# Four cross-attention blocks on eight cores: the one-head layers as two chains of jobs, one per tile of 128 tokens

### Which function is being tuned?

```python
def attention_block(q_in, kv_in, wq, bq, wk, bk, wv, bv, g, b):
    Q = q_in @ wq + bq
    K = kv_in @ wk + bk
    V = kv_in @ wv + bv
    scores = jnp.einsum('bsd,btd->bst', Q, K) * SCALE
    A = jax.nn.softmax(scores, axis=-1)
    out = jnp.einsum('bst,btd->bsd', A, V)
    return layernorm(out + q_in, g, b)
...
```

### What does the change do?

Each job of the one-head layers becomes two, one for each tile t, from the query projection to the store. A chain depends on the other one nowhere: tile t waits for its own turn, norm and bias only. The units of PSUM of scores and turned probabilities change from the pair A, B to the rotating three. The filler matmuls stand ahead of three turns of the first tile only. The loads of ScalarE's function tables move: Gelu's to behind the last turned probabilities of "c", Exp's to behind the second hidden layer.

```diff
-    both7 = [("turn", 7, 0), ("turn", 7, 1)]
-    add(("qd", "m"), "R", [mm(HT), act(HT)], both7)
-    add(("own",), "R", [mm(P, 2.5, False), dve(HT)], both7 + [("kd", 1), ("qd", "m")])
...
+    for t in range(OT):
+        add(("qd", "m", t), "R", [mm(P), act(P)], [("turn", 7, t)])
+        add(("own", t), "R", [mm(P, 1.25, False), dve(P)], [("turn", 7, t), ("kd", t), ("qd", "m", t)])
+        add(("bias", "m", t), None, [pool(P)], [("own", t)])
...
+        for t in range(OT):
...
+            if a != "m":
+                add(("qd", a, t), "R", [mm(P), act(P)], [last[t]])
+            add(("Sd", a, t), "R", [mm(n), dve(n), act(n, 1, 1), ("ACT", 0.1)], [("qd", a, t)] + keys)
+            add(("pt", a, t), "R", [mm(P, 5 if a == "m" else 2.5, False), act(512 if a == "m" else 256)], [("Sd", a, t)])
+            add(("pv", a, t), "R", [mm(D, 4 if a == "m" else 2), dve_sb(P), ("DVE", 0.1 + SEM_HOP)], [("pt", a, t)])
+            if a == "d":
+                add(("store", t), None, [("SP", 0.1)], [("pv", a, t)])
+                continue
+            own_norm(k, t, ("pv", a, t))
+            own_norm(k + 1, t, ("hat", k, t))
...
-        KEPT_BUSY = {("turn", 8, 0): 11, ("turn", 9, 0): 11, ("turn", 10, 0): 8, ("pv", "m"): 1, ("pt", "c"): 2,
-                     ("pv", "c"): 1, ("Sd", "c"): 1, ("pt", "d"): 2, ("pv", "d"): 1, ("Sd", "d"): 1, ("qd", "c"): 1,
-                     ("qd", "d"): 1, ("h1",): 1, ("h2",): 1}
+        KEPT_BUSY = {("turn", 8, 0): 6, ("turn", 9, 0): 6, ("turn", 10, 0): 4}
...
-        TABLE_AFTER = {2: ACT.Gelu, 9: ACT.Gelu, 10: ACT.Exp}
+        TABLE_AFTER = {("pt", "c"): ACT.Gelu, ("h2",): ACT.Exp}
...
+        def act_fetch_for_next(act, job):
+
+            if job[0:-1] in TABLE_AFTER and all(ORDER["ACT"].index(job) >= ORDER["ACT"].index((*job[0:-1], t))
+                                                for t in range(OT)):
+                act_fetch(act, TABLE_AFTER[job[0:-1]])
...
             elif what == "store":
-                await_taken(sp, ("pv", "d"))
-                sp.dma_start(out.rearrange("(t p) d -> p t d", p=P), to[:, :, :]).then_inc(stored, 16)
+                t = job[1]
+                await_taken(sp, ("pv", "d", t))
+                sp.dma_start(out[t * P:(t + 1) * P, :], to[:, t, :]).then_inc(stored, 16)
```

More of the change, by code:

```diff
@@ L266, in plan, with own_norm @@
         add(("vx", a), "R", [mm(D, 2), dve(D, 2)], [("kx", a)])
-    both7 = [("turn", 7, 0), ("turn", 7, 1)]
-    add(("qd", "m"), "R", [mm(HT), act(HT)], both7)
-    add(("own",), "R", [mm(P, 2.5, False), dve(HT)], both7 + [("kd", 1), ("qd", "m")])
-    add(("bias", "m", 0), None, [pool(HT)], [("own",)])
-    last = None
+    def own_norm(k, t, src):
+        add(("stats", k, t), None, [dve(P), dve(10, 2), ("DVE", SEM_HOP), ("POOL", 0.72 + SEM_HOP)], [src])
+        add(("hat", k, t), None, [dve_sb(P, 2), ("DVE", SEM_HOP)], [("stats", k, t)])
+        return ("hat", k, t)
@@ L272, in plan @@
+    last = {}
+    for t in range(OT):
+        add(("qd", "m", t), "R", [mm(P), act(P)], [("turn", 7, t)])
+        add(("own", t), "R", [mm(P, 1.25, False), dve(P)], [("turn", 7, t), ("kd", t), ("qd", "m", t)])
+        add(("bias", "m", t), None, [pool(P)], [("own", t)])
     for a, k in (("m", 6), ("c", 8), ("d", None)):
-        keys = {"m": [("kd", 0), ("kd", 1), ("vd", 0), ("vd", 1), ("own",)], "c": [("kx", "c"), ("vx", "c")],
-                "d": [("kx", "d"), ("vx", "d")]}[a]
         n = T if a == "m" else S
-        if a != "m":
-            add(("qd", a), "R", [mm(HT), act(HT)], [last])
@@ L278, in plan @@
[L278 to L296, removed]
+        for t in range(OT):
+            keys = {"m": [("kd", 0), ("kd", 1), ("vd", 0), ("vd", 1), ("own", t)], "c": [("kx", "c"), ("vx", "c")],
+                    "d": [("kx", "d"), ("vx", "d")]}[a]
+            if a != "m":
[8 more added lines that the diff above has]
+            own_norm(k + 1, t, ("hat", k, t))
+            turn = 8 if a == "m" else 9
+            if a == "m":
+                add(("bias", "c", t), None, [pool(P)], [("hat", k + 1, t)])
+            add(("turn", turn, t), "R", [mm(P, 1.25, False), act(P)], [("hat", k + 1, t)])
+            last[t] = ("turn", turn, t)
+            if a == "c":
+                add(("h1", t), "R", [mm(P), act(P)], [last[t]])
+                add(("h2", t), "R", [mm(D), dve(P), act(P)], [("h1", t)])
+                own_norm(10, t, ("h2", t))
+                add(("turn", 10, t), "R", [mm(P, 1.25, False), act(P)], [("hat", 10, t)])
+                last[t] = ("turn", 10, t)
@@ L559, in four_cross_attention_blocks @@
         hid_half, gate_half, lin_half = (sem(n + "_half") for n in ("hid", "gate", "lin"))
[L560 to L563, removed]
         dmaxed = sem("dmaxed")
@@ L671, in pe_turn @@
                 await_taken(pe, ("ffn", 1, hf))
-            src = xo if k in (8, 9, 10) else half(x if k == 7 else tm, hf)
             ps = claim(pe, job)
+            if k in (8, 9, 10):
+                pe.transpose(ps[:, 0:P], xo[:, hf, :], ident[:, :]).then_inc(fills(job), 1)
+                return
+            src = half(x if k == 7 else tm, hf)
             for t in range(TPH):
@@ L843, in pe_feature_major, with own_columns, own @@
             pe.matmul(ps[:, 0:src.shape[-1]], w, src, start=True, stop=True).then_inc(fills(job), 1)
-        def own_columns(t=None):
-            o, n = (0, T) if t is None else (t * SHARE * P, SHARE * P)
-            return fm[:, o:o + n].rearrange("p (n s) -> p s n", s=SHARE)[:, 0, :]
+        def own_columns(t):
+            return fm[:, t * SHARE * P:(t + 1) * SHARE * P].rearrange("p (n s) -> p s n", s=SHARE)[:, 0, :]
+        def own(t):
+            return slice(t * P, t * P + P)
         def one_head_keys(a):
@@ L853, in pe_one_head_scores @@
         def pe_one_head_scores(pe, job):
-            a = job[1]
-            await_taken(pe, ("qd", a))
+            _, a, t = job
+            await_taken(pe, ("qd", a, t))
             for key in ([("kd", hf) for hf in range(HALVES)] if a == "m" else [("kx", a)]):
@@ L858, in pe_one_head_scores @@
             ps = claim(pe, job)
[L859 to L862, removed]
+            pe.matmul(ps[:, 0:KEYS[a]], qd[:, own(t)], one_head_keys(a)[:, :], start=True, stop=True)\
+              .then_inc(fills(job), 1)
         def pe_turn_probs(pe, job):
-            a = job[1]
@@ L866, in pe_turn_probs @@
-            pe.wait_ge(tile_weighed, nth[("ACT", ("Sd", a))])
+            _, a, t = job
+            await_taken(pe, ("Sd", a, t))
             ps = claim(pe, job)
[L868 to L875, removed]
+            for kt in range(NT if a == "m" else 2):
+                m = P if a == "m" else (P, SB)[kt]
+                mm = pe.transpose(ps[0:m, kt * P:kt * P + P], probs[:, t, kt * P:kt * P + m], ident[:, :])
@@ L877, in pe_one_head_values @@
+            mm.then_inc(fills(job), 1)
         def pe_one_head_values(pe, job):
-            a = job[1]
-            pe.wait_ge(tile_copied, nth[("ACT", ("pt", a))])
+            _, a, t = job
+            await_taken(pe, ("pt", a, t))
             for key in ([("vd", hf) for hf in range(HALVES)] if a == "m" else [("vx", a)]):
                 await_taken(pe, key)
[L882 to L893, removed]
+            o = claim(pe, job)[:, 0:D]
@@ L894, in pe_one_head_values @@
+            if a == "m":
+                for kt in range(NT):
+                    mm = pe.matmul(o, probs_t[:, t, kt, :], vd[:, kt, :], start=(kt == 0), stop=(kt == NT - 1))
+            else:
+                pe.matmul(o, probs_t[:, t, 0, :], vx_a[a][:, :], start=True, stop=False)
+                mm = pe.matmul(o, probs_t[0:SB, t, 1, :], vx_b[a][:, :], start=False, stop=True)
             mm.then_inc(fills(job), 1)
-        KEPT_BUSY = {("turn", 8, 0): 11, ("turn", 9, 0): 11, ("turn", 10, 0): 8, ("pv", "m"): 1, ("pt", "c"): 2,
-                     ("pv", "c"): 1, ("Sd", "c"): 1, ("pt", "d"): 2, ("pv", "d"): 1, ("Sd", "d"): 1, ("qd", "c"): 1,
-                     ("qd", "d"): 1, ("h1",): 1, ("h2",): 1}
+        KEPT_BUSY = {("turn", 8, 0): 6, ("turn", 9, 0): 6, ("turn", 10, 0): 4}
@@ L962, in pe_job @@
             elif what == "own":
-                for hf in range(HALVES):
-                    await_taken(pe, ("turn", 7, hf))
+                t = job[1]
+                await_taken(pe, ("turn", 7, t))
                 ps = claim(pe, job)
-                for t in range(OT):
-                    mm = pe.transpose(ps[:, t * D:(t + 1) * D], own_columns(t), ident[:, :])
-                mm.then_inc(fills(job), 1)
+                pe.transpose(ps[:, 0:D], own_columns(t), ident[:, :]).then_inc(fills(job), 1)
             elif what == "qd":
-                a = job[1]
+                _, a, t = job
                 w = pe_weight(pe, ONE_HEAD[a])
[L973 to L978, removed]
+                await_taken(pe, ("turn", {"m": 7, "c": 8, "d": 10}[a], t))
+                pe_feature_major(pe, job, w, own_columns(t) if a == "m" else fo[:, own(t)])
```

(143 more changed lines are left out.)

### What did one profiled run look like?

One profiled execution on the slowest core, in us unless ns is written; L12 is line 12 of the kernel. 1 busy time (PEld: TensorE's weight loads), 2 busy tenths in 40 slices (PEclk: granted clock), 3 DMA queues, 4 the chain that ended last, 5 costly groups with the idle time before them and its releaser, 6 DMA issues.

```text
span 315.5 us, 5886 instructions; the slowest of 8 cores (313.3 to 315.5 us)
## 1 busy us (share of the span) xinstructions
PE 241.9 (77%) x2082; PEld 132.1 (42%) x2082; DVE 179.6 (57%) x477; ACT 156.4 (50%) x265; POOL 53.1 (17%) x122
## 2 busy tenths in 40 slices
PE   1414499999999673747999999989599878759574
PEld 1313265554554532522343444444243467535232
DVE  6894385666785354289757766357262464351531
ACT  2202046666667943310488877767547454403232
POOL 8950010000002021010110002012011110020100
PEclk9999999999999995595599999999956999996879
DMA  3039798000000134105100000300300000000000
GB/s 112 5 42 134 210 257 264 2 1 4 0 2 3 31 57 127 48 24 153 25 3 0 2 3 0 102 2 20 83 1 2 0 2 1 0 2 0 0 0 17
DMA packets 19938, 13.74 MB, mean 44 GB/s; under 512 B 4237, under 2 KB 19527, under 8 KB 19783
## 3 DMA queue, kind: packets, MB, share of 16 engines
q1 hardware_dynamic: 19287, 12.83, 16.6%
q10 hardware_dynamic: 624, 0.54, 0.6%
HBM read 8.83 MB, written 4.54 MB: 42 GB/s over the span
## 4 chain that ended last, share of the span: by engine, by line
PE 46%; DVE 16%; ACT 11%; DMA 11%; issue 9%; POOL 3%; SPq 2%; POOLq 0%; DVEq 0%; ACTq 0%
PE psum L771 8%; PE psum L801 8%; PE psum L733 5%; DVE mx L1273 4%; DVE parts L1353 4%; ACT E L1086 3%; DMA q_stack<-q_scratch 3%; ACT q_stack L1074 3%; DMA k_scratch<-parts 3%; PE psum L831 3%; DMA k_stack<-k_scratch 3%; PE psum L797 2%; PE psum L725 2%; PE psum L750 2%; PE psum L675 2%
## 5 line engine op out<-in xcount | busy, mean ns | idle before, releaser
L1273 DVE TENSOR_REDUCE mx<-psum 128x2 f32<-128x308 f32 (+5 forms) x176 | 94.0, 583 | 44.0 <-PE psum L729 10.9
L1086 ACT ACTIVATE E<-psum 128x1024 f32<-128x1024 f32 (+1 forms) x72 | 70.1, 976 | 30.5 <-PE psum L771 20.8
L1074 ACT COPY q_stack<-psum 2x512 bf16<-2x512 bf16 x48 | 27.5, 572 | 26.4 <-PE psum L750 25.7
L771 PE MATMUL psum<-q_stack,k_stack 114*128 114x256 bf16 (+1 forms) x224 | 35.9, 271 | 2.6 <-ACT E L1086 1.7
L733 PE MATMUL psum<-k_stack,q_stack 114*128 114x512 bf16 (+3 forms) x96 | 28.7, 338 | 7.8 <-DMA k_stack<-k_scratch 6.7
L801 PE MATMUL psum<-E,v_self 128*9 128x256 f32 (+1 forms) x448 | 32.8, 366 | 0.9 <-ACT acc_s L1094 0.5
L1504 POOL TENSOR_SCALAR nm<-mx 128x8 bf16<-128x8 f32 x24 | 5.7, 239 | 144.6 <-DVE mx L1273 92.1
L771 PEld LDWEIGHTS psum<-q_stack,k_stack 114*128 114x128 bf16 x224 | 20.4, 99 | 16.3 <-issue 4.8
L1033 ACT ACTIVATE fm<-psum,col 128x256 f32<-128x256 f32 x10 | 5.6, 563 | 31.9 <-PE psum L675 31.7
L729 PE MATMUL psum<-k_stack,q_stack 114*128 114x256 bf16 x64 | 14.8, 349 | 6.4 <-DVE mx L1273 2.8
L1492 POOL TENSOR_TENSOR rs<-ve,nhalf 128x2 f32<-128x2 f32 x17 | 12.2, 719 | 43.7 <-DVE ve L1227 43.6
(11 more groups left out here) (166 smaller groups left out, 385.6 us busy)
## 6 DMA issues: line engine op xcount, KB each, us to landing
q_stack<-q_scratch SPq DMA_DIRECT2D x12, 192.0 KB, 3.5
wset<-in_weights SPq DMA_DIRECT2D x1, 1664.0 KB, 15.9
k_stack<-k_scratch SPq DMA_DIRECT2D x8, 192.0 KB, 4.1
q_scratch<-parts SPq DMA_DIRECT2D x6, 192.0 KB, 2.7
bc<-in_bc SPq DMA_DIRECT2D x1, 960.0 KB, 11.1
wset<-in_weights SPq DMA_DIRECT2D x1, 832.0 KB, 8.2
q_scratch<-parts SPq DMA_DIRECT2D x6, 128.0 KB, 2.3
k_scratch<-parts SPq DMA_DIRECT2D x4, 192.0 KB, 3.4
```

The costliest lines, as they stand in the source:

```text
L771: mm = pe.matmul(ps[:, j * HT:j * HT + HT - q0], k, q, start=True, stop=not masked)
L1074: i = act.copy(q_stack[r:r + NEG, HALVES * a + hf, 4 * g + r // TILE_ROWS:4 * g + 4:2, :], ps.bitcast(BF16)[r:r + NEG, 0:2 * HT].rearrange ...
L1086: r = act.activation(e[:, :, 0:m], ps.rearrange("p (j t) -> p j t", j=4)[:, :, 0:m], ACT.Exp)
L1273: dve.tensor_reduce(o, src, AX.X, ALU.max).then_inc(frees(job), 1)
```

### How long did it take before?

| | |
|---|---|
| median of 3 runs | 318.49 us (317.73 to 320.73) |
| the profiled execution | 317.34 us |
| its span on the slowest core | 315.5 us (all cores 313.3 to 315.5) |
| busy in the span | PE 77%, DVE 57%, ACT 50%, POOL 17% |
| chain that ended last, by engine | PE 46%, DVE 16%, ACT 11%, DMA 11%, issue 9% |
| scores of the first one-head layer begin | 271.34 us |

### Did it help?

The kernel now needs 0.68% less time.

The split kernel takes 317.27 us (median of 20 runs, 315.88 to 327.83); the kernel before takes 319.69 us in 20 runs beside it. The ratio is 0.9932, with a 95% interval of 0.9907 to 0.9956: 0.7% faster, which is between 1.4 and 3.0 us. The ratio leaves out the few runs in which the cores of one die ran slower than the others, the 327.83 us among them. The profiled execution took 318.47 us; the spans of its cores run from 309.8 to 316.7 us.

The account below looks back on a forecast made before the run. The prediction took latency to bound the last 44 us: about 9.5 us gained for the first tile, less 1 for the second's lag, 1.5 for VectorE and 1 for the clock, net 6 off 318.5, so 312.5 us, range 308.5 to 316.5.

Parts of the forecast that it names:

- 2 for fillers: Filler matmuls inside the one-head layers go; they stand on the chain with about 2 us in all.
- the second tile's lag: At the end of the kernel: the second tile sets the end and starts about 1 us behind.
- 1.5 for VectorE: In the norm pairs both tiles' statistics, scalings and additions fill most of VectorE; the chains delay each other, 1.5 us.
- 1 for the clock: In the last 44 us, with fewer fillers left, PE work at the lower clock level costs another 1 us.
- What one tile alone saves: From the first one-head layer's scores to the store: the first tile gains about 9.5 us together.
- halved norm steps, turns and projections: One tile pays half: 1.7 us twice, about 1.5 in the third norm, about 2 in layers two and three.
- the earlier load of the activation table: Before the last query activation: the table load of 1.28 us runs earlier, which gains 0.7 us.
- The norm pairs: After a layer, one tile alone pays half: about 1.4 us less on DVE, 0.3 on PE; 1.7 us, twice.
- What the second tile costs: At the end and in the norm pairs: about 1 us for starting behind, 1.5 us for mutual delay on VectorE.
- The fillers and the clock: In the one-head layers: fillers removed from the chain, about 2 us gained; lower TensorE clock, 1 us lost.
- The rival that the forecast named: In the tail: lower TensorE clock and chains waiting behind each other lose the gain, about 320 us; no separate chance given.

### Why was the prediction wrong?

The forecast was 312.5 us, 6 us under the 318.5 of the kernel before, with 308.5 to 316.5 as the range; 317.27 us was measured, against 319.69 for the kernel before. The direction was right, the size was not. In what follows m, c and d are the three one-head attention layers in their order; a turn is the transposition of a tile on TensorE behind a norm, and the norm pairs are the two norms ahead of the first turn and the two ahead of the second.

**The main cause.** Two chains that run side by side through the one-head layers hold each other up by 7.1 us, where 1.5 were allowed for, and the cut of the filler matmuls, whose results nobody reads, costs 2.2 us by the clock instead of gaining time. From the first scores of the one-head layers to the end the kernel before takes 44.2 us and the split kernel 42.9 (medians over the 8 cores). With the old fillers put back into the split kernel it is 40.7; with the fillers cut in the old kernel it is 46.5. So the split is worth 3.4 to 3.6 us, where the forecast's terms make 5 (9.5 less 2 for fillers, 1 for the second tile's lag and 1.5 for VectorE). The cut of the fillers loses 2.2 to 2.4, where they make a gain of 1 (2 of fillers, less 1 for the clock).

**What one tile alone saves: right in the sum, by luck.** The forecast took 9.5 us for the first tile, from halved norm steps, turns and projections, from the fillers (about 2 us) and the earlier load of the activation table; the value addition of layer c stands in two of its terms (0.3 us). With the second tile left out, the last value addition starts at 32.0 us after the first scores on four of the cores (32.3 by the median of all), where that of both tiles stood at 41.2 before: 9.2 us. But with the fillers cut and both tiles still in one step it stood at 43.6. So one tile instead of two saves 11.6 us, where 7.5 were forecast, and the fillers, forecast as a gain of 2, lose 2.4: the two errors cancel. The norm pairs were sized well, 1.6 us saved in each (5.71 to 4.12 and 4.10) for 1.7 forecast.

**What the second tile costs: a step that failed.** The forecast took 1 us for the second tile's later start and 1.5 us for the share of VectorE. The lag at the last value addition is 1.45 us (39.15 and 40.6); but beside the other chain the first one needs 39.15 us where it needs 32.0 alone, so the delay is 7.1 us and not 1.5. In layers c and d the granted clock was 0.50 to 0.59 beside the other chain and 0.50 alone, so the delay isn't the clock's. Of the 7.1 us, 3.7 lie in the two norm pairs, 2.2 between the second and the third turn and 1.2 in layers c and d. The error lay in taking what VectorE leaves free as room to spare. Its 4.67 us of work in a norm pair of 5.71 left at most 1.0 us to win for the tile that ends second; cut into single tiles the same pair is 5.84 us of work in 6.43, because steps that ran back to back for two tiles now stand apart and small steps come twice. The second tile's first turn therefore comes at 12.07 us, just where both tiles' turn was before (12.06), and the whole gain of that layer is gone for the tile that sets the end. Two runs show this. Without one VectorE step of 0.34 us in each norm, which a lone chain hides behind GpSimd, the first turns come 1.1 us earlier and the stretch falls from 42.9 to 40.8 us; with two jobs of the first tile moved ahead on VectorE, to 41.5. So both the amount of work and the one fixed order count: at the end of layer c VectorE stood idle for 1.03 us at the second tile's value addition while the first tile's statistics were ready behind it. These two gains, 2.1 and 1.4 us, were not tried together, and how the rest of the 7.1 us divides among the engines isn't shown.

**The fillers and the clock: the other step that failed.** The forecast charged the fillers on the chain as pure cost, about 2 us, and allowed 1 us for a lower clock without them. In layer d the split kernel was granted 0.50 on six of 8 cores and 0.59 on two, where the kernel before had 0.96 to 1.00 on seven; in layer c the difference was smaller (0.50 to 0.58, and 0.60 to 0.77 before). Taken out of the old kernel alone, the fillers made it slower, ratio 1.0044 (1.0006 to 1.0082), with 2.4 us more in the stretch. The loss of 2.2 to 2.4 us is net of the time that the fillers themselves took, so it stands against the forecast's gain of 1 and not against its 1 us for the clock. The Trainium skill says in "TensorE: Matmul & The Clock Gate", section "What's actually happening", that the throttled clock is the default and activity releases it, between 1.2 and 2.4 GHz; the two levels of 0.50 and 1.00 in these windows agree.

**The rival that the forecast named.** At about 320 us it set the case in which TensorE stays at the lower clock and each chain waits behind the other's jobs, so that all is lost. Both were there; they took most of the gain and not all of it.

**What stays open.** The stretch explains 1.2 us, and the projections ahead of it 0.1 (from the last addition of the block before to the first scores it took 3.11 us and takes 3.01, on every core). The medians of 20 runs differ by 2.4 us, with 1.4 to 3.0 by the interval. The rest lies further ahead or between profiled runs; on the profiled cores the first scores begin between 267 and 274 us, too widely spread to settle it. The other units of PSUM and the moved table loads were in every run of the split form, and what they did by themselves isn't shown.

### What carries over to other kernels?

Before two chains replace one, add up per stretch what each engine does for both chains: the later chain can't end before the fullest engine has done both. Here VectorE's 5.84 us of work in a norm pair set the second tile's turn behind it, whatever one tile saves. And where TensorE waits often, matmuls whose results nobody reads are not only a cost: taking them out lost 2.2 to 2.4 us here, and that is best tried by itself, apart from a change of structure.

### What did the runs show of the hardware that was not expected?

Two VectorE steps without a wait between them overlapped: a pair of 128x128 steps took 0.61 us and a single one 0.35, so the second of a pair starts some 0.26 us after the first, while steps that wait for one another start 0.38 to 0.39 us apart. So a step cut in two doesn't take half of the pair's time. The Trainium skill, in "VectorE: DVE Perf Modes", section "The DRAIN you can't avoid", has the next instruction wait for an empty pipe, and notes that one that is not held starts earlier; the 0.61 us agree with the note.

GpSimd's power took 0.73 us for two columns and 0.56 to 0.60 us for one, so that the two tiles' powers together cost more than the pair did.
